# Attention scores in four 32-column strips, probabilities turned by VectorE, rescaling on GpSimd

### Which function is being tuned?

```python
scores = jnp.einsum('bqhd,bkhd->bhqk', x @ wq.T, x @ wk.T)     # split in 16 heads; no scale
probs  = jax.nn.softmax(scores.astype(jnp.float32), axis=-1)
x = layernorm(x + (jnp.einsum('bhqk,bkhd->bqhd', probs, x @ wv.T) @ wo.T))
logits = x @ Wr.T + br                                          # 8 experts, the best one is taken
h = jnp.einsum('nd,erd->ner', x, A)                             # rank 64
y = jnp.einsum('ner,eor->neo', h, B) / 64                       # times the weight of the best expert
x = layernorm(x + selected(y))
```

### What was edited?

A step now takes 32 queries against all 4096 keys. The 32 columns of queries are the stationary operand of four strips of the array, 32 columns each; every strip streams its own 1024 keys and writes to its own 32 partitions, so a step still fills 128 partitions x 1024 scores, and a row of scores lies in four partitions. The largest of four partial maxima and the sum of four partial sums are brought together by two small fp32 products with a constant matrix (`same_row`), once in four steps. VectorE turns the probabilities by 32x32 transposes of fp32 words (pairs of bf16) straight into the layout that the product with V reads, which now takes every second bf16. The eight TensorE transposes of a step, their PSUM bank and their copies are gone; the rescaling goes from VectorE to GpSimd, in the same queue as its loads.

```diff
     NG = 4 * H
-    TLAG = 10
-    VLAG = TLAG + 17
-    TINY = float(2.0 ** -126)
+    FLAG = 11
+    PLAG = 10
+    VLAG = FLAG + 16
...
-    OFIRST, ORATE, NIN = NSTEP - 11, 6, 14
+    OFIRST, ORATE, NIN = NSTEP - 9, 6, 13
...
+            def reload(hp, t):
+                if hp + 1 < H and t == 2:
+                    weights(hp + 1)
+                eng.wait_ge(sPJ, job_no[("V", hp, t - 2) if t >= 2 else ("V", hp - 1, t + 6)] + 1)
+                eng.dma_start(XB[t % 2][:, :], xch.ap()[t, :, :]).then_inc(sX[t % 2], 16)
+
+            def rescale(i):
+                R, c = i // 4, i % 4
+                b = (R % 4) * 4
+                if c == 0:
+                    eng.wait_ge(sG, R + 1)
+                p = PB[R % 4][:, c * 1024:(c + 1) * 1024]
+                eng.tensor_scalar(p, p, gch[:, b + c:b + c + 1], 1.0, ALU.mult, ALU.mult).then_inc(sRS, 1)
...
+            for s in range(NSTEP + PLAG):
+                for hp, t in reload_after.get(s - 1, ()):
+                    reload(hp, t)
+                if s == WO_TURN:
+                    eng.wait_ge(sPJ, len(jobs))
+                    eng.wait_ge(sS, NSTEP - 64)
+                    wo(0)
+                    residual(0)
+                    wo(1)
+                    residual(1)
+                    wo(2)
+                    wo(3)
+                if s >= PLAG:
+                    rescale(s - PLAG)
...
             def scores(s):
-                h, r, c = s // 64, (s % 64) // 4, s % 4
+                h, r = s // 64, s % 64
                 if s % 64 == 0:
                     eng.wait_ge(sPE, job_no[("K", h, 7)] + 1)
                 if s >= 2:
                     eng.wait_ge(sE, s - 1)
+                keys = KB[h % 2].rearrange("p (t u) -> p t u", t=8)
                 for j in range(2):
-                    mm = eng.matmul(psS[:, (s % 2) * 1024 + j * 512:(s % 2) * 1024 + (j + 1) * 512],
-                                    QB[h % 2][:, r * 128:(r + 1) * 128],
-                                    KB[h % 2][:, c * 1024 + j * 512:c * 1024 + (j + 1) * 512],
-                                    start=True, stop=True)
+                    for a in range(4):
+                        mm = eng.matmul(psS[32 * a:32 * a + 32, (s % 2) * 1024 + j * 512:(s % 2) * 1024 + (j + 1) * 512],
+                                        QB[h % 2][:, r * 32:(r + 1) * 32],
+                                        keys[:, 4 * j:4 * j + 4, 128 * a:128 * a + 128],
+                                        start=True, stop=True)
                 mm.then_inc(sS, 1)
 
-            def turned(i):
-                R, c = i // 4, i % 4
-                eng.wait_ge(sRS, i + 1)
-                if i >= 1:
-                    acts, dves = evac_count(i - 1)
-                    eng.wait_ge(sTA, acts)
-                    eng.wait_ge(sTD, dves)
-                for w in range(8):
-                    mm = eng.transpose(psQ[:, w * 128:(w + 1) * 128],
-                                       PB[R % 4][:, c * 1024 + w * 128:c * 1024 + (w + 1) * 128], identb[:, :])
-                mm.then_inc(sTP, 1)
+            def gather(R):
+                if R == 0:
+                    eng.wait_ge(sLd, 48)
+                else:
+                    eng.wait_ge(sG, R)
+                eng.wait_ge(sSP, R + 1)
+                eng.matmul(psX[:, (R % 2) * 16:(R % 2) * 16 + 16], same_row,
+                           spread[:, (R % 2) * 16:(R % 2) * 16 + 16], start=True, stop=True).then_inc(sGA, 1)
+
+            def denominators(R):
+                eng.wait_ge(sPA, R + 1)
+                eng.matmul(psX[:, 32 + (R % 2) * 4:36 + (R % 2) * 4], same_row,
+                           part[:, (R % 2) * 4:(R % 2) * 4 + 4], start=True, stop=True).then_inc(sDN, 1)
...
                 for kt in range(first, last):
                     mm = eng.matmul(psO[:, :],
                                     VB[(G // 4) % 2][:, kt * 128:(kt + 1) * 128],
-                                    PT[G % 2][:, kt * 512:(kt + 1) * 512],
+                                    PT[G % 2].rearrange("p (b q e) -> p b q e", b=16, e=2)[:, (kt // 4) * 2 + kt % 4 // 2, :, kt % 2],
...
-                if 0 <= s - 1 - TLAG < NSTEP:
-                    turned(s - 1 - TLAG)
+                if s % 4 == 2 and 0 <= s // 4 - 1 < NRB:
+                    gather(s // 4 - 1)
...
+                if s % 4 == 0 and 0 <= s // 4 - 2 < NRB:
+                    denominators(s // 4 - 2)
...
-            def place(i):
-                G, j, c = i // 16, (i // 4) % 4, i % 4
-                eng.wait_ge(sTP, i + 1)
-                if G >= 2:
-                    eng.wait_ge(sAV, G - 1)
-                eng.copy(PT[G % 2].bitcast(F32).rearrange("p (k q) -> p k q", k=32)[:, 8 * c:8 * c + 8, j * 64:(j + 1) * 64],
-                         psQ[:, :].bitcast(F32).rearrange("p (k q) -> p k q", k=8)).then_inc(sTA, 1)
-
             def exponent(s):
                 R, c = s // 4, s % 4
-                b = (R % 3) * 4
+                b = (R % 4) * 4
                 eng.wait_ge(sM, s + 1)
                 if c == 0 and R >= 4:
-                    eng.wait_ge(sTP, 4 * (R - 3))
+                    eng.wait_ge(sTD, 4 * (R - 3))
                 eng.activation(PB[R % 4][:, c * 1024:(c + 1) * 1024], psS[:, (s % 2) * 1024:(s % 2 + 1) * 1024],
                                AF.Exp, bias=negm[:, b + c:b + c + 1],
                                accum_out=lsum[:, b + c:b + c + 1]).then_inc(sE, 1)
 
             def factors(R):
-                b = (R % 3) * 4
-                eng.wait_ge(sN, R + 1)
-                eng.activation(fch[:, b:b + 4], negm[:, b:b + 4], AF.Exp, scale=np.float32(-1.0),
-                               bias=negM[:, R % 3:R % 3 + 1]).then_inc(sF, 1)
+                b = (R % 4) * 4
+                eng.wait_ge(sBE, R + 1)
+                eng.activation(fch[:, b:b + 4], below[:, b:b + 4], AF.Exp).then_inc(sF, 1)
...
-                i = s - 1 - TLAG
-                if 0 <= i < NSTEP and not on_dve(i):
-                    place(i)
...
                 if s < NSTEP:
                     exponent(s)
-                    if s % 4 == 3:
-                        factors(s // 4)
+                if s % 4 == 2 and 0 <= s // 4 - 1 < NRB:
+                    factors(s // 4 - 1)
...
             def maximum(s):
-                R, c = s // 4, s % 4
-                b = (R % 3) * 4
+                b = (s // 4 % 4) * 4 + s % 4
                 eng.wait_ge(sS, s + 1)
-                eng.reduce_max(negm[:, b + c:b + c + 1], psS[:, (s % 2) * 1024:(s % 2 + 1) * 1024],
+                eng.reduce_max(negm[:, b:b + 1], psS[:, (s % 2) * 1024:(s % 2 + 1) * 1024],
                                axis=AX.X, negate=True).then_inc(sM, 1)
-                if c == 3:
-                    eng.wait_ge(sM, s + 1)
-                    eng.tensor_reduce(negM[:, R % 3:R % 3 + 1], negm[:, b:b + 4], axis=AX.X,
-                                      op=ALU.min).then_inc(sN, 1)
-
-            def gains(R):
-                b = (R % 3) * 4
+
+            def spread_out(R):
+                b = (R % 4) * 4
+                eng.wait_ge(sM, 4 * R + 4)
+                if R == 0:
+                    eng.wait_ge(sLd, 48)
+                if R >= 2:
+                    eng.wait_ge(sGA, R - 1)
+                eng.tensor_tensor(spread[:, (R % 2) * 16:(R % 2) * 16 + 16].rearrange("p (a c) -> p a c", a=4),
+                                  negm[:, b:b + 4].unsqueeze(1).broadcast_to([128, 4, 4]),
+                                  own_group.rearrange("p (a c) -> p a c", a=4), ALU.mult).then_inc(sSP, 1)
+
+            def differences(R):
+                b = (R % 4) * 4
+                eng.wait_ge(sGA, R + 1)
+                eng.tensor_reduce(least[:, :], psX[:, (R % 2) * 16:(R % 2) * 16 + 16].rearrange("p (a c) -> p c a", a=4),
+                                  axis=AX.X, op=ALU.min).then_inc(sLE, 1)
+                eng.wait_ge(sLE, R + 1)
+                eng.tensor_sub(below[:, b:b + 4], least[:, :], negm[:, b:b + 4]).then_inc(sBE, 1)
+
+            def products(R):
+                b = (R % 4) * 4
                 eng.wait_ge(sF, R + 1)
                 eng.wait_ge(sE, 4 * R + 4)
-                eng.scalar_tensor_tensor(den[:, 0:4], fch[:, b:b + 4], 1.0, lsum[:, b:b + 4], ALU.mult, ALU.mult,
-                                         accum_out=den[:, 4:5]).then_inc(sDV, 1)
-                eng.wait_ge(sDV, 2 * R + 1)
-                eng.reciprocal(den[:, 5:6], den[:, 4:5]).then_inc(sDV, 1)
-                eng.wait_ge(sDV, 2 * R + 2)
-                eng.tensor_scalar(gch[:, b:b + 4], fch[:, b:b + 4], den[:, 5:6], None, ALU.mult).then_inc(sG, 1)
-
-            def rescale(R, c):
-                b = (R % 3) * 4
-                if c == 0:
-                    eng.wait_ge(sG, R + 1)
-                p = PB[R % 4][:, c * 1024:(c + 1) * 1024]
-                eng.tensor_scalar(p, p, gch[:, b + c:b + c + 1], TINY, ALU.mult, ALU.max).then_inc(sRS, 1)
-
-            def place(i):
```

(97 more changed lines are left out.)

### What does the profiler show before the change?

How to read it: one execution, slowest core, us unless ns; L and a number is a source line. 1 busy time by engine, 2 the same in 40 slices (tenths; PEclk the granted TensorE clock), 3 DMA queues, 4 the chain that set the end, 5 groups by cost and what they waited for, 6 DMA issues and landing times.

```text
span 3040.1 us, 61280 instructions; the slowest of 8 cores (3024.7 to 3040.1 us)
## 1 busy us (share of the span) xinstructions
PE 2888.1 (95%) x20032; PEld 1546.2 (51%) x20032; DVE 2146.7 (71%) x4144; ACT 2114.6 (70%) x3874; POOL 91.0 (3%) x172
## 2 busy tenths in 40 slices
PE   5599999999999999999999999999999998999996
PEld 2245555555555555555555555555555553444442
DVE  0077777777777777777777877777777779635554
ACT  1177777777777777777777777777777778746665
POOL 0000000000000000000000000000000000000000
PEclk9899999999999999999999999999999999999998
DMA  9976666675757575757474747475656547172221
GB/s 143 150 128 118 119 122 119 117 133 115 136 106 131 107 131 115 136 101 149 92 145 101 139 99 145 93 144 107 133 118 122 104 92 129 46 163 78 69 70 70
DMA packets 44558, 352.14 MB, mean 116 GB/s; under 512 B 4448, under 2 KB 20832, under 8 KB 23008
## 3 DMA queue, kind: packets, MB, share of 16 engines
q0 software_dynamic: 24192, 314.62, 56.2%
q1 hardware_dynamic: 20064, 33.60, 3.2%
HBM read 637.64 MB, written 25.17 MB: 218 GB/s over the span
## 4 chain that ended last, share of the span: by engine, by line
PE 86%; DMA 7%; issue 3%; DVE 2%; ACT 2%; ACTq 0%; DVEq 0%; POOL 0%; POOLq 0%
PE psP L328 33%; PE psQ L354 14%; PE psS L340 13%; PE psO L368 13%; PE psD L386 7%; DMA big<-xch 6%; PE psE L460 2%; PE psH L446 2%; PE psP L323 1%; DVE negm L626 1%; DMA big<-wh 1%; ACT big L499 0%; ACT big L515 0%; DVE big L649 0%; PE psT L419 0%
## 5 line engine op out<-in xcount | busy, mean ns | idle before, releaser
L626 DVE TENSOR_REDUCE negm<-psS 128x1 f32<-128x1024 f32 x1024 | 1250.6, 1221 | 303.9 <-PE psS L340 301.6
L328 PE MATMUL psP<-big 128*128 128x512 bf16 x5120 | 1286.9, 382 | 78.1 <-DMA big<-xch 76.5
L515 ACT ACTIVATE big<-psS,negm 128x1024 bf16<-128x1024 f32 x768 | 859.6, 1119 | 382.5 <-DVE negm L626 380.9
L328 PEld LDWEIGHTS psP<-big 128*128 128x128 bf16 x5120 | 461.5, 98 | 460.2 <-issue 102.1
L340 PE MATMUL psS<-big 128*128 128x512 bf16 x2048 | 609.4, 379 | 15.1 <-ACT big L515 11.5
L368 PE MATMUL psO<-big 128*128 128x512 bf16 x2048 | 598.6, 379 | 0.0
L506 ACT COPY big<-psQ 128x512 f32<-128x512 f32 x784 | 456.4, 582 | 108.4 <-PE psQ L354 105.5
L354 PEld LDWEIGHTS psQ<-identb,big 128*128 128x128 bf16 x6144 | 396.7, 98 | 218.2 <-issue 74.3
L354 PE MATMUL psQ<-identb,big 128*128 128x128 bf16 x6144 | 467.9, 219 | 9.0 <-issue 2.6
L515 ACT ACTIVATE pb<-psS,negm 128x1024 bf16<-128x1024 f32 x256 | 286.6, 1120 | 148.1 <-DVE negm L626 147.7
L649 DVE TENSOR_SCALAR big<-big,gch 128x1024 bf16<-128x1024 bf16 x768 | 336.3, 480 | 0.0
(11 more groups left out here) (80 smaller groups left out, 1293.3 us busy)
## 6 DMA issues: line engine op xcount, KB each, us to landing
big<-xch POOLq DMA_DIRECT2D x128, 2048.0 KB, 14.7
big<-wh POOLq DMA_DIRECT2D x15, 1536.0 KB, 23.4
adram<-ost SPq DMA_DIRECT2D x64, 128.0 KB, 6.9
big<-woch POOLq DMA_DIRECT2D x4, 2048.0 KB, 40.3
big<-adram SPq DMA_DIRECT2D x4, 2048.0 KB, 13.4
y<-big SPq DMA_DIRECT2D x8, 1024.0 KB, 4.3
y<-pb SPq DMA_DIRECT2D x8, 1024.0 KB, 4.1
big<-xres POOLq DMA_DIRECT2D x13, 512.0 KB, 7.5
```

Source lines behind the costliest of these rows:

```text
L328: mm = eng.matmul(bank, WB[hp % 2][:, m * 2048 + k * 128:m * 2048 + (k + 1) * 128], XB[t % 2][:, k * 512:(k + 1) * 512], start=(k == 0), s ...
L515: eng.activation(PB[R % 4][:, c * 1024:(c + 1) * 1024], psS[:, (s % 2) * 1024:(s % 2 + 1) * 1024], AF.Exp, bias=negm[:, b + c:b + c + 1], ...
L626: eng.reduce_max(negm[:, b + c:b + c + 1], psS[:, (s % 2) * 1024:(s % 2 + 1) * 1024], axis=AX.X, negate=True).then_inc(sM, 1)
```

### What were the times without the change?

| what | before |
|---|---|
| time, median of 3 runs | 3040.84 us (3038.82 to 3186.95) |
| profiled execution: its own span, slowest core | 3040.1 us |
| spans of the 8 cores | 3024.7 to 3040.1 us |
| granted TensorE clock, mean of a core | 0.986 to 0.989 |
| PE busy (matmuls) | 2888.1 us, 95% |
| DVE (VectorE) busy | 2146.7 us, 71% |
| ACT (ScalarE) busy | 2114.6 us, 70% |
| POOL (GpSimd) busy | 91.0 us, 3% |
| DMA | 352.14 MB, mean 116 GB/s |
| chain that ended last | PE 86%, DMA 7%, issue 3%, DVE 2%, ACT 2% |

### Faster or slower?

Change in run time: -0.8%.

The changed kernel took 3016.52 us (median of 4 runs, 3015.83 to 3017.54); the kernel before took 3039.93 us beside it. The ratio is 0.992, 95% interval 0.9904 to 0.9935: about 24 us less, a small gain clear of noise, where 60 us were forecast.

A forecast was written before the change was run, and what follows sets the result against it. TensorE was taken to bound the stage: at 2.35 us a step instead of 2.45, 0.1 us x 38 steps x 15 heads gave 57 us off 3040.1 us, forecast as 2980 us, range 2880 to 3170.

The forecast's parts named there:

- VectorE's sum: VectorE's step: maxima 1.22 us, transposes 0.69, six small operations per four steps 0.24; 2.15 us, close behind TensorE.
- TensorE's sum: TensorE's step: transposes' 0.42 us gone, 0.15 to 0.35 added for layout changes and small products; 2.2 to 2.4 us.
- the rival in which they run one after another: Score strips do not stream together: six more matmuls of 0.19 us a step, about 3,800 us; slower in all 0.32.
- The milder rival: TensorE's layout change waits out a matmul, 0.38 us, twice a step: 2.50 us, about 3,090 us; slower in all 0.32.
- The load argument: GpSimd's x loads: four short windows a head, 15.8 us against 14.7 us landing, hardly shrink; only 38 of 64 steps count.
- the 57 counted: Gain in the long x-load windows: 0.1 us a step x 38 steps x 15 heads = 57 us.

### Why was the prediction wrong?

The forecast was 2980 us, 60 us less than before; measured were 3016.52 us, 24 us less. The direction and the range held, the size did not.

**The main cause.** The eight transposes of a step held 14% of the chain of waits before, 426 us, and are gone from TensorE. Three things took most of that back. Splitting the score matmuls in strips, put alone into the kernel before, cost 189 us. The two small fp32 products cost about 88 us: by so much a kernel became slower when each of them was computed twice. And VectorE's small operations that read two tensors from SBUF could not end while a rescaling on GpSimd ran. This hold cost 85 us (70 to 106 by the intervals): with one operand of each in PSUM instead, the kernel took 2931.14 us, about 110 us less than before. The first two costs were allowed for in the forecast; the hold was not, and it is why the gain stayed at 24 us.

The three were measured in different kernels and need not add up; taken as a sum they leave about 40 us that no run assigns. Part of it may be the last head, which has no projections: VectorE bounds there (74.8 of 80 us busy) and the stage grew by 21 us, of which the operands in PSUM gave back 7 (176.8 us against 184.1). Another part may be the product with V, which now reads every second bf16 and shows 0.45 us for two matmuls where it was 0.43, about 20 us on 1024 steps as an estimate; no run isolates that.

**The step that failed: VectorE's sum.** The prediction priced six small operations at 0.16 us each and had VectorE at 2.15 us a step, just behind TensorE. Four of the six do take 0.15 to 0.17 us. The two others, a subtraction on 4 elements a partition and a multiplication by a constant on 16, took 804 and 405 ns, 227 us more of VectorE in all, because the rescaling now ran on GpSimd at the same time: every one of the long ones ended with a rescaling, and with one operand in PSUM both fell to 0.16 and 0.17 us. The prediction asked only whether GpSimd would be fast enough, and it was (1.12 us a step, 41% busy); that a busy GpSimd could slow VectorE's own instructions had no term. In a stretch of 314 us with projections VectorE came to 287.8 us busy, and TensorE, which should have been alone in front, stood idle for 14.5 us (the sum of its groups' idle times), 0.11 us a step; with the operands in PSUM it was 1.6 us.

**TensorE's sum held.** 0.15 to 0.35 us a step were allowed for layout changes and small products; 189 us / 1024 = 0.18 us for the strips and 88 us / 1024 = 0.09 us for the products make 0.27. The strips do stream together (eight matmuls in 0.55 us, the change of layout behind them included), so the rival in which they run one after another, about 3,800 us, fell. The milder rival, a change of layout that waits out a whole matmul (0.19 us more each), had the right kind of cost and put it at twice what it was (0.37 us a step, 0.18 measured). With the hold gone a step took 2.33 us, close to the 2.35 that the prediction used; with it, 2.41.

**Priced well from neighbours.** The 32x32 transposes at the price of a copy of as many words: 0.69 us expected, 0.70 measured. The rescaling on GpSimd at the pace of the maxima: 1.2 us expected, 1.12 measured.

**The load argument failed too.** It was said that four of the eight x tiles of a head, the short ones, could hardly shrink, since a load lands after 14.7 us and GpSimd asked for one after 15.8 us, so that only 38 of 64 steps were counted. But those waits were for TensorE to free a buffer, at TensorE's own pace, and TensorE waited only 1.0 us of 314 for loads in the kernel before. GpSimd's timeline of the kernel with the operands in PSUM:

```profile
1140.01 0.58 POOL L239 DMA_DIRECT2D big<-xch  x1 [1.98 <-PE psP L347]
1153.88 0.58 POOL L239 DMA_DIRECT2D big<-xch  x1 [4.04 <-PE psP L347]
1169.22 0.58 POOL L239 DMA_DIRECT2D big<-xch  x1 [2.85 <-PE psP L347]
1184.69 0.58 POOL L239 DMA_DIRECT2D big<-xch  x1 [5.96 <-PE psP L347]
1199.01 0.58 POOL L239 DMA_DIRECT2D big<-xch  x1 [3.65 <-PE psP L347]
```

The loads of the short tiles follow each other by 13.9 to 15.5 us here, 59.0 us for four where it was 63.6 before, and the projections still waited only 1.5 us of 314 for them. And the load itself took less, 13.8 us in the changed kernel. The limit begins further down: with full-width scores and the operands in PSUM together, at 2.26 us a step, TensorE waited 15.0 us of 314 for loads. Counting all 960 steps with projections, 0.1 us each, would have made 96 us of the 57 counted, and the forecast would have missed by more. So two errors of opposite sign cancelled in part, and that the forecast came as near as it did is luck.

### What carries over to other kernels?

When work moves to an idle engine, price not only the move but what that engine shares with the one that it is meant to relieve: here a rescaling that fitted well on GpSimd made VectorE operations of 4 elements last until a rescaling ended, 0.80 us on average in place of 0.16. A small operation with two SBUF tensors beside a busy GpSimd is worth a look at its duration against its like; one operand in PSUM was enough. And when two engines lie within a tenth of a microsecond a step, relieving one shows little: here the operands in PSUM gave 85 us, score matmuls of full width (which leave out three quarters of the scores, and show time only) 74 us, and both together 195 us.

### What did the runs show of the hardware?

- A VectorE operation that reads two tensors from SBUF did not end while a rescaling on GpSimd ran. In the changed kernel 230 of 1024 such operations took over 0.2 us, up to 3515 ns for 128x4 elements, and each ended within 0.06 us of the end of a rescaling: in the two cases shown the one in progress and the one behind it. With one operand in PSUM none of 1024 took over 0.2 us, though 257 lay wholly inside a rescaling.
- Going from full-width matmuls to four 32-column strips and back cost about 0.1 us each way, 0.18 us a step by the run with strips alone (189 us over 1024 steps). Apart from that, eight matmuls of 32 columns streamed as fast as two of 128.
- An elementwise pass with a scalar per partition over 128x1024 bf16 took GpSimd 1.12 us, 480 ns on VectorE before.
- In the last head TensorE's mean granted clock was 1.00, the level of 2.4 GHz, in the kernel before (2530 to 2610 us), 0.87 in the changed kernel (2480 to 2560 us) and 0.80 with the operands in PSUM (2450 to 2530 us): the last two lie between the levels of 1.2 and 2.4 GHz. In the changed kernel the strips waited 15.8 us of 60 for the exponentials there (2540 to 2600 us), so this need not have cost time; no run separates it.
